# Gated cross-attention layer with a mixture of experts: Q products from split float32 operands, the last pair's softmax sums sent ahead of the K copies, the first norm on VectorE

## Chip, cores and metric

The kernel runs on one core of a Trainium2 chip. The metric is the device time of one launch in microseconds (us); the time of a kernel is the median of its runs. Engines are named as the profile names them: PE is TensorE (PEld its weight loads), DVE is VectorE, ACT is ScalarE, POOL is GpSimd, SP is SyncE, which here does nothing but issue DMAs.

## What is computed

`x` is 8 x 512 x 256 (batch elements, queries, features), the context is 8 x 1024 x 192. There are 8 heads of 64 dimensions.

```python
# cross-attention, then a mixture of experts, each added to x with a tanh gate
q = (layernorm(x) @ Wq).reshape(B, Nq, 8, 64)
k = (ctx @ Wk).reshape(B, Nc, 8, 64)
v = (ctx @ Wv).reshape(B, Nc, 8, 64)
attn = softmax(einsum('bihd,bjhd->bhij', q, k) * 64 ** -0.5, axis=-1)
out = einsum('bhij,bjhd->bihd', attn, v).reshape(B, Nq, 512) @ Wo + bo
x = x + tanh(g_xattn) * out
xf = layernorm(x)
# router: softmax of 8 logits, best 2 experts a token; expert: relu(xf @ w1.T + b1) @ w2.T + b2
# and one shared expert for all tokens
x = x + tanh(g_ffn) * (weighted experts + shared expert)
```

Everything is float32. In this kernel a float32 product is made in one of two ways: as one float32 matmul, or as three matmuls of type fp32r ("f32r"), each operand split into a high part (the value rounded to fp32r) and a low part (the value less the high part), of which high x high, high x low and low x high are summed in PSUM.

## The kernel before, in words

It is written in raw engine programs with semaphores: each engine has its own list of instructions, in the order in which Python emits them.

**Prologue.** Weights, the first `x` and the first context are loaded (SP and ACT each issue a part). The first element is normalised (statistics on DVE, the power -1/2 on POOL in `rstd_of`, a shift on DVE in `tile_shift`, scale and shift on ACT in `tile_normal`), turned by PE (`transposes`, into PSUM) and copied out by DVE (`xt_out`, into `xnT`). Context and the K and V weights are split into high parts (ACT) and low parts (DVE: `ctx_low`, `weight_low`). Then come the first Q and K products, the row maxima of the first two heads and the first V products.

**Attention.** `element(b, first, last)` stands once in every engine's program. It has four windows `w` (one for each pair of heads) of 16 steps `t` (two heads x eight blocks of 128 keys). In a step PE makes the scores of a block (`score_step`, two matmuls), ACT takes their exponential twice (`probs`, and `p_hi` rounded), POOL subtracts (`low_part`, `p_lo`), and three steps later PE multiplies with V (`pv_step`, three matmuls). The work of the next window, the next element and the one before is strewn into the steps at fixed places, given by a table at the end of the program (`T_Q`, `T_K`, `T_DEN`, `T_NORM`, `T_OUT`, `T_RSTD` ...). So `q_product` of the next pair stands in step 0 of a window, `k_product` in steps 1 and 2, and half of the steps hold a `max_scores` whose row maximum DVE takes (`row_max`).

**The border of two elements.** The last pair of an element ends inside the first window (`w` = 0) of the next. There its sums of exponentials go a long way round, in this order: DVE copies them from PSUM (`sums_out`, step 3, into `denp`); SP spreads them over the partitions with two DMAs (`spread_sums`, into `dens`); DVE takes the reciprocal (`sums`, at step `T_DEN[0]`, into `rdens`); SP stores `rdens` to DRAM, waits, and loads it back as a broadcast with two DMAs (into `denp`); POOL multiplies the pair's output `oT` with it (`norm_pair`, at step `T_NORM[0]`); PE then makes the output projection (`out_product`, four of them in steps 12 to 15), which waits for `norm_pair`. There are seven such borders. Ahead of the spread SP's list has `q_again` (two copies of Q rows) and `k_again` (two copies of K) for the pair of the next window. POOL's list also has `rstd_of` for the coming element at step `T_RSTD`.

**Experts.** After the attention come the shared expert, routing tables, 72 expert tiles and the sum of it all. The change doesn't touch this.

Of the kernel before, what the change touches and what calls it, by code (L numbers as in the profile page):

```python
# [27 lines left out]
P = 128  # L28
# [39 lines left out]
def flamingo_layer(nc, x, ctxT, g_xattn, g_ffn, Wq, Wk, Wv, Wo, bo, gate_wT, w1T, b1, w2T, b2, ws1T, bs1, ws2T,  # L68
                   bs2, out):
    ctx = ExitStack()  # L70
    with ctx:
# [27 lines left out]
        pads_i = sb("pads_i", [P, 3, P], I32)  # L99
        pads = sb("pads", [P, ROWS])  # L100
        zero_rows = sb("zero_rows", [P, D])
# [58 lines left out]
        wq = sb_a("wq", [P, DCH, INNER])  # L160
        xnT = sb_a("xnT", [P, DCH, NQ])
        xn = sb_a("xn", [P, TT, D])
        ctx_raw = xn[:].rearrange("p t d -> p (t d)")
        ctx_first = [xb[i][:].rearrange("p t d -> p (t d)") for i in (1, 2)]
# [9 lines left out]
        probs = sb_a("probs", [P, NB, NQ])  # L174
        p_lo = sb_a("p_lo", [P, NP, NQ], F32R)
        p_hi = sb_a("p_hi", [P, NP, NQ], F32R)
        oT = sb_a("oT", [P, PAIRS, NQ])
# [62 lines left out]
        q_twice, k_twice = sem("q_twice"), sem("k_twice")  # L240
        v_full, v_sb, xt_full, xt_sb = sem("v_full"), sem("v_sb"), sem("xt_full"), sem("xt_sb")
# [38 lines left out]
        def _(sp):  # L280
            def load_ctx(b):

                need(sp, xt_full, b * DCH + DCH)
                sp.dma_start(ctx_raw, ctxT[b, 0:P, :]).then_inc(ctx_in, 16)
# [51 lines left out]
            sp.dma_start(ids_dram[:, 0].rearrange("(p i) -> p i", p=P), pads[:]).then_inc(pads_out, 16)  # L336
            sp.dma_start(xn2_dram[TOKENS:, :], zero_rows[:]).then_inc(zero_out, 16)
# [36 lines left out]
            for b in range(BATCH):  # L374
                q_again(b, 1)
                k_again(b, 1)
                if b:
                    spread_sums(b - 1, PAIRS - 1)
                q_again(b, 2)
                k_again(b, 2)  # L380
                spread_sums(b, 0)
                if b:
                    x1_store(b - 1)
                q_again(b, 3)
                k_again(b, 3)
# [12 lines left out]
                spread_sums(b, PAIRS - 2)  # L398
                if b < BATCH - 2:
                    x_load(b + 2)  # L400
# [43 lines left out]
        def _(pool):  # L444
# [71 lines left out]
            def rstd2_of(b):  # L516
# [8 lines left out]
            nc.gpsimd.iota(pads_i[:], pattern=[[0, 3], [1, P]], base=TOKENS, channel_multiplier=0).then_inc(ids_const, 1)  # L525
            nc.gpsimd.iota(tile_of_i[:], pattern=[[0, 1]], base=0, channel_multiplier=1).then_inc(ids_const, 1)
            nc.gpsimd.memset(zero_rows[:], 0.0).then_inc(b_const, 1)
            nc.gpsimd.memset(ones[:].bitcast(F32), 1.0).then_inc(b_const, 1)
            nc.gpsimd.memset(earlier[:].bitcast(F32), 1.0).then_inc(b_const, 1)
            pool.wait_ge(b_const, 3)  # L530
            nc.gpsimd.affine_select(out=earlier[:], in_=earlier[:].bitcast(F32), compare_op=ALU.is_gt, fill=0.0, base=0,
                                    pattern=[[1, P]], channel_multiplier=-1).then_inc(b_const, 1)
            for b in range(BATCH):
                element(b, b == 0, b == BATCH - 1)
# [49 lines left out]
        def _(act):  # L584
# [3 lines left out]
            act.dma_start(wq[:], Wq.rearrange("(c p) n -> p c n", p=P)).then_inc(w_in, 16)  # L588
# [88 lines left out]
            def tile_normal(b, t):  # L677
                act.wait_ge(ln_shift, b + 1)
# [23 lines left out]
            for t in range(TT):  # L702
                tile_normal(0, t)
            ctx_high(0, 0)
            act.wait_ge(w_in, 16 * N_W)
            nc.scalar.copy(wk0_hi[:], w_raw[0]).then_inc(w_hi_ok, 1)
# [61 lines left out]
        def _(dve):  # L768
# [11 lines left out]
            def tile_sums(b):  # L780
                dve.wait_ge(stat, b + 1)
                need(dve, ln_shift, b)
# [245 lines left out]
            tile_shift(0)  # L1028
# [6 lines left out]

            ctx_low(0, 0)
# [26 lines left out]
            nc.vector.tensor_copy(pads[:], pads_i[:].rearrange("p a b -> p (a b)")[:, 0:ROWS]).then_inc(ids_const, 1)  # L1063
# [145 lines left out]
        def _(pe):  # L1209
# [177 lines left out]
            pe.wait_ge(w_in, 16 * N_W)  # L1387
# [122 lines left out]
T_O, T_O7, T_O0, T_SUM, T_DEN, T_NORM, T_OUT, T_RES = 4, 3, 16, 5, (7, 8), (11, 11), (12, 13, 14, 15), 14  # L1510
T_BN, T_LN, T_RSTD, T_SHIFT, T_XN, T_XT = (7, 8), 9, 10, 12, ((0, 13), (0, 14), (0, 15), (1, 0)), (3, 5)
# [56 lines left out]
```

## Time and profile before

| | |
|---|---|
| median of 3 runs | 1582.14 us (1581.3 to 1582.62) |
| the profiled execution | 1578.85 us, of which its span 1577.1 us |
| PE busy | 1468.6 us, 93% of the span |
| POOL, ACT, DVE busy | 984.7, 875.8 and 871.2 us |
| prologue | 0 to 52.7 us |
| attention, 8 elements | 52.7 to 1089.4 us |
| rest: last output, experts, sum | to 1577.1 us |

Terms of the sum below are taken from the span; what lies around it in the profiled execution is 1.75 us, and the median of the runs is 3.29 us above the profiled execution. A matmul of the profile is pipelined: its modelled duration overlaps the next one, so what it costs a busy PE is the distance from start to start, not its duration. One float32 matmul shows as two records.

### The profile page before, as it was taken

The numbers are of one execution on the slowest core, as the hardware profiler recorded it, in microseconds if no ns is written. First come the engines' busy times: TensorE is split into PE (matmuls) and PEld (weight loads), VectorE is DVE, ScalarE is ACT, GpSimd is POOL, SyncE is SP. The second block draws the span as 40 slices with busy tenths as digits, with TensorE's granted clock in tenths as the row PEclk, the third lists the DMA queues.
The fourth block names the chain that finished last, engine by engine and source line by source line (L and its number), as shares of the span: only waits on it lengthen the run. The fifth ranks groups of instructions, "written<-read, shape, count | busy, mean of one in ns | idle before, by whom it ended". The sixth has DMA issues, their size and how long they took to land. (4 is left out here: it accounts for less than half of the span.)

```text
span 1577.1 us, 21081 instructions
## 1 busy us (share of the span) xinstructions
PE 1468.6 (93%) x6137; PEld 1093.0 (69%) x6137; DVE 871.2 (55%) x1412; ACT 875.8 (56%) x1630; POOL 984.7 (62%) x861
## 2 busy tenths in 40 slices
PE   3999999999999999999999999999487999999978
PEld 1677777777777777777777777776354676776745
DVE  5667657756766776676677577655131222222244
ACT  2588768658757876866886686686021222222211
POOL 3478658668858858876886885788123666544300
PEclk8899999999999999999999999999799999999999
DMA  4112113113211311311231131125841222222173
GB/s 133 28 35 68 48 36 86 47 28 81 75 27 41 101 41 28 95 47 28 57 86 47 41 88 28 41 62 181 234 144 51 64 64 64 68 64 64 51 244 112
DMA packets 78588, 115.50 MB, mean 73 GB/s; under 512 B 19844, under 2 KB 54148, under 8 KB 78224
## 3 DMA queue, kind: packets, MB, share of 16 engines
q1 hardware_dynamic: 67632, 90.74, 20.2%
q0 software_dynamic: 8992, 18.96, 3.9%
q10 hardware_dynamic: 1856, 4.47, 1.2%
q8 instruction: 55, 0.90, 0.3%
q14 instruction: 53, 0.43, 0.1%
HBM read 62.18 MB, written 26.65 MB: 56 GB/s over the span
## 5 line engine op out<-in xcount | busy, mean ns | idle before, releaser
L485 POOL TENSOR_TENSOR p_lo<-probs,p_hi 128x512 fp32r<-128x512 f32 x512 | 664.5, 1315 | 278.8 <-ACT p_hi L643 277.4
L935 DVE TENSOR_REDUCE mcol<-psMS 128x1 fp32r<-128x1024 f32 x256 | 313.3, 1224 | 163.7 <-PE psMS L1270 160.6
L641 ACT ACTIVATE probs<-bank 128x512 f32<-128x512 f32 x512 | 307.4, 600 | 165.7 <-PE bank L1298 154.8
L643 ACT ACTIVATE p_hi<-bank 128x512 fp32r<-128x512 f32 x512 | 305.1, 596 | 0.0
L1297 PE MATMUL bank<-q,k 128*128 128x512 f32 x512 | 224.8, 439 | 0.6
L1311 PE MATMUL bank<-p_hi,v_hi 128*128 128x512 f32 x512 | 205.3, 401 | 5.0 <-POOL p_lo L485 5.0
L1298 PE MATMUL bank<-q,k 128*128 128x512 f32 x512 | 202.4, 395 | 0.0
L1313 PE MATMUL bank<-p_lo,v_hi 128*128 128x512 f32 x512 | 201.7, 394 | 0.0
L1312 PE MATMUL bank<-p_hi,v_lo 128*128 128x512 f32 x512 | 200.7, 392 | 0.0
L1270 PE MATMUL psMS<-k,q 128*128 128x512 f32 x512 | 163.2, 400 | 7.9 <-DVE mcol L935 5.6
L560 POOL DMA_INDIRECT y_dram<-ys,id_i x72 | 70.5, 979 | 115.6 <-DVE ys L1169 113.1
L1464 PE MATMUL bank<-w,xsT 128*128 x288 | 137.5, 600 | 2.5 <-DVE hid L1161 1.9
L1482 PE MATMUL bank<-w,hidT 128*128 x576 | 136.4, 380 | 1.2 <-ACT hidT L756 0.9
L1161 DVE TENSOR_TENSOR hid<-bank,b1r 128x512 f32<-128x512 f32 x72 | 49.8, 691 | 154.5 <-PE bank L1473 145.8
L1297 PEld LDWEIGHTS bank<-q,k 128*128 128x128 f32 x512 | 96.6, 189 | 38.2 <-DVE q L941 7.9
L1311 PEld LDWEIGHTS bank<-p_hi,v_hi 128*128 128x128 f32 x512 | 96.3, 188 | 36.9 <-POOL p_lo L485 16.3
L1270 PEld LDWEIGHTS psMS<-k,q 128*128 128x128 f32 x512 | 97.0, 191 | 32.8 <-issue 11.1
L756 ACT ACTIVATE hidT<-bank 128x512 f32<-128x512 f32 x72 | 43.0, 597 | 134.4 <-PE bank L1482 134.4
L1298 PEld LDWEIGHTS bank<-q,k 128*128 128x128 f32 x512 | 96.8, 189 | 24.4 <-issue 7.4
L1482 PEld LDWEIGHTS bank<-w,hidT 128*128 128x128 f32 x576 | 103.8, 190 | 13.0 <-issue 1.8
L1313 PEld LDWEIGHTS bank<-p_lo,v_hi 128*128 128x128 f32 x512 | 96.2, 188 | 22.7
L1312 PEld LDWEIGHTS bank<-p_hi,v_lo 128*128 128x128 f32 x512 | 96.5, 188 | 21.5
(182 smaller groups left out, 2152.8 us busy)
## 6 DMA issues: line engine op xcount, KB each, us to landing
k<-k SPq DMA_DIRECT2D x64, 256.0 KB, 3.5
q<-q SPq DMA_DIRECT2D x64, 128.0 KB, 2.3
denp<-rden_dram SPq DMA_DIRECT2D x64, 128.0 KB, 2.9
w<-y_dram SPq DMA_DIRECT2D x16, 512.0 KB, 8.8
xb<-in_x SPq DMA_DIRECT2D x8, 512.0 KB, 4.6
x_dram<-xb SPq DMA_DIRECT2D x8, 512.0 KB, 3.8
xn_dram<-xn SPq DMA_DIRECT2D x8, 512.0 KB, 5.1
xn2T_dram<-xn2T SPq DMA_DIRECT2D x8, 512.0 KB, 3.2
```

What stands on the lines that cost most here:

```text
L485: nc.gpsimd.tensor_tensor(p_lo[:, n % NP, :], probs[:, n % NB, :], p_hi[:, n % NP, :].bitcast(F32), ALU.subtract).then_inc(p_lo_ok, 1)
L641: nc.scalar.activation(probs[:, n % NB, :], psS[n % 2], ACT.Exp, scale=SCALE).then_inc(exp_done, 1)
L643: nc.scalar.activation(p_hi[:, n % NP, :], psS[n % 2], ACT.Exp, scale=SCALE).then_inc(p_hi_ok, 1)
L935: nc.vector.reduce_max(mcol[:, h % 2, t:t + 1], psMS[:], AX.X).then_inc(mx_done, 1)
L1270: last = nc.tensor.matmul(psM[half], q2[p % 2][e][:, 0, t * P:t * P + P], k2[p % 2][e][:, 0, KEYS * half:KEYS * half + KEYS], start=True, ...
L1297: nc.tensor.matmul(psS[n % 2], k[:, 0, cols], q[:, 0, :], start=True, stop=False)
L1298: nc.tensor.matmul(psS[n % 2], k[:, 1, cols], q[:, 1, :], start=False, stop=True).then_inc(s_full, 1)
L1311: nc.tensor.matmul(psO[h % 2][:], hi, p_hi[:, n % NP, :], start=(c == 0), stop=False)
L1312: nc.tensor.matmul(psO[h % 2][:], lo, p_hi[:, n % NP, :], start=False, stop=False)
L1313: nc.tensor.matmul(psO[h % 2][:], hi, p_lo[:, n % NP, :], start=False, stop=(c == CC - 1)).then_inc(pv_done, 1)
L1464: last = nc.tensor.matmul(psH[:], xsT[:, c, :], w12[:, bass.ds(e, 1), c * FF:c * FF + FF].rearrange("p a f -> p (a f)"), start=(c == 0), s ...
L1482: last = nc.tensor.matmul(psY[:, 0:D], hidT[:, f, :], w12[:, bass.ds(e, 1), at:at + D].rearrange("p a d -> p (a d)"), start=(f == 0), stop ...
```

## The change

The change does five things.

1. **Q products.** `wq` is loaded raw (into memory that `probs` uses later), ACT makes `wq_hi`, DVE makes the low part `wq`. `xt_out` now makes two tiles of the turned `x`, `xnT_hi` and the low part `xnT`. `q_product` has six fp32r matmuls in place of two float32 ones, the same 512 columns each.
2. **SP at a border.** `spread_sums(b - 1, 3)` stands ahead of `k_again(b, 1)`, not behind it.
3. **Table.** `T_DEN[0]` goes from step 7 to 6, `T_NORM[0]` from 11 to 10, and `T_RSTD` from 10 to 11.
4. **First norm.** For element 0 DVE normalises, four `tensor_scalar` instructions; the shift and ACT's four activations fall away for it.
5. **Memory.** `pads`, `pads_i` and `zero_rows` move into `xn`, so POOL fills them after the first transposes, and SP waits for their stores once before it overwrites them.

SP, at the border of elements 0 and 1 (k_10 and k_11 are the next pair's K tiles, q_10 and q_11 its Q tiles), before:

```order
L305 DMA q_10<-q_10 64x512
L305 DMA q_11<-q_11 64x512
L312 DMA k_10<-k_10 64x1024
L312 DMA k_11<-k_11 64x1024
L320 DMA dens<-denp 64x1x8 x2
L324 DMA rden_dram<-rdens 128x8
L327 DMA denp<-rden_dram 64x512 x2
```

SP at the same place, after:

```order
L312 DMA q_10<-q_10 64x512
L312 DMA q_11<-q_11 64x512
L327 DMA dens<-denp 64x1x8 x2
L331 DMA rden_dram<-rdens 128x8
L334 DMA denp<-rden_dram 64x512 x2
L319 DMA k_10<-k_10 64x1024
L319 DMA k_11<-k_11 64x1024
```

The five DMAs of the sums moved ahead of the two K copies.

POOL at the same border (oT<-oT,denp is `norm_pair`, rstd is `rstd_of`, p_lo is one `low_part` a step), before:

```order
L485 TENSOR_TENSOR p_lo<-probs,p_hi 128x512 x15
L464 TENSOR_SCALAR rstd<-mean 128x4
L466 TENSOR_TENSOR rstd<-rstd,minus_half 128x4
L485 TENSOR_TENSOR p_lo<-probs,p_hi 128x512
L478 TENSOR_TENSOR oT<-oT,denp 128x512
L485 TENSOR_TENSOR p_lo<-probs,p_hi 128x512 x10
```

POOL there, after:

```order
L492 TENSOR_TENSOR p_lo<-probs,p_hi 128x512 x15
L485 TENSOR_TENSOR oT<-oT,denp 128x512
L492 TENSOR_TENSOR p_lo<-probs,p_hi 128x512
L471 TENSOR_SCALAR rstd<-mean 128x4
L473 TENSOR_TENSOR rstd<-rstd,minus_half 128x4
L492 TENSOR_TENSOR p_lo<-probs,p_hi 128x512 x10
```

`norm_pair` and `rstd_of` changed places around the `low_part` of step 11.

DVE in the prologue, from the first norm to the low parts ahead of the first K product, before:

```order
L791 SCALAR_TENSOR_TENSOR shift<-mean,rstd 128x4
L925 COPY xnT<-bank 128x512 x2
L899 TENSOR_TENSOR ctx<-xb,ctx_hi 128x1024
L1034 TENSOR_TENSOR wk<-oT,wk_hi 128x512 x2
L899 TENSOR_TENSOR ctx<-xb,ctx 64x1024
```

DVE there, after:

```order
L1043 TENSOR_SCALAR xn<-xb,mean,rstd 128x256 x4
L934 CAST xnT_hi<-bank 128x512
L936 TENSOR_TENSOR xnT<-bank,xnT_hi 128x512
L934 CAST xnT_hi<-bank 128x512
L936 TENSOR_TENSOR xnT<-bank,xnT_hi 128x512
L1053 TENSOR_TENSOR wq<-probs,wq_hi 128x1024
L907 TENSOR_TENSOR ctx<-xb,ctx_hi 128x1024
L1050 TENSOR_TENSOR wk<-oT,wk_hi 128x512 x2
L907 TENSOR_TENSOR ctx<-xb,ctx 64x1024
```

Four normalising instructions, two subtractions of the turned `x` and one of `wq` came in; the shift went.

The diff, cut to its core:

```diff
-        wq = sb_a("wq", [P, DCH, INNER])
-        xnT = sb_a("xnT", [P, DCH, NQ])
+        wq = sb_a("wq", [P, DCH, INNER], F32R)
+        xnT_hi = sb_a("xnT_hi", [P, DCH, NQ], F32R)
...
+        wq_raw = probs[:, 0:DCH, :]
...
+        wq_hi = sb_a("wq_hi", [P, DCH, INNER], F32R)
+        xnT = sb_a("xnT", [P, DCH, NQ], F32R)
...
             def load_ctx(b):
                 need(sp, xt_full, b * DCH + DCH)
+                if b == 1:
+                    sp.wait_ge(pads_out, 16)
+                    sp.wait_ge(zero_out, 16)
                 sp.dma_start(ctx_raw, ctxT[b, 0:P, :]).then_inc(ctx_in, 16)
...
             for b in range(BATCH):
                 q_again(b, 1)
-                k_again(b, 1)
                 if b:
                     spread_sums(b - 1, PAIRS - 1)
+                k_again(b, 1)
                 q_again(b, 2)
...
+            pool.wait_ge(xt_full, DCH)
+            nc.gpsimd.memset(zero_rows, 0.0).then_inc(b_const, 1)
+            nc.gpsimd.iota(pads_i, pattern=[[0, 3], [1, P]], base=TOKENS, channel_multiplier=0).then_inc(ids_const, 1)
...
-            for t in range(TT):
-                tile_normal(0, t)
             ctx_high(0, 0)
             act.wait_ge(w_in, 16 * N_W)
+            nc.scalar.copy(wq_hi[:], wq_raw).then_inc(wq_hi_ok, 1)
             nc.scalar.copy(wk0_hi[:], w_raw[0]).then_inc(w_hi_ok, 1)
...
             def xt_out(b, c):
                 dve.wait_ge(xt_full, b * DCH + c + 1)
-                nc.vector.tensor_copy(xnT[:, c, :], psW[bank_of("xt", 0, c)][:]).then_inc(xt_sb, 1)
+                need(dve, q_full, b * PAIRS)
+                nc.vector.tensor_copy(xnT_hi[:, c, :], psW[bank_of("xt", 0, c)][:]).then_inc(xt_hi_ok, 1)
+                dve.wait_ge(xt_hi_ok, b * DCH + c + 1)
+                nc.vector.tensor_tensor(xnT[:, c, :], psW[bank_of("xt", 0, c)][:], xnT_hi[:, c, :].bitcast(F32), ALU.subtract
+                                        ).then_inc(xt_sb, 1)
...
             tile_sums(0)
-            tile_shift(0)
+            dve.wait_ge(ln_var, 1)
+            dve.wait_ge(ln_rstd, 2)
+            for t in range(TT):
+                nc.vector.tensor_scalar(xn[:, t, :], xb[0][:, t, :], mean[:, t, 0:1], rstd[:, t:t + 1],
+                                        ALU.subtract, ALU.mult).then_inc(xn_ok, 1)
...
+            dve.wait_ge(wq_hi_ok, 1)
+            nc.vector.tensor_tensor(wq[:], wq_raw, wq_hi[:].bitcast(F32), ALU.subtract).then_inc(wq_lo_ok, 1)
             ctx_low(0, 0)
...
             def q_product(b, p):
                 pe.wait_ge(xt_sb, b * DCH + DCH)
                 ps = job("q", p, 0, q_lo_ok, 2 * (b * PAIRS + p + 1))
+                heads = slice(p * P, p * P + P)
                 for c in range(DCH):
-                    last = nc.tensor.matmul(ps[:], wq[:, c, p * P:p * P + P], xnT[:, c, :], start=(c == 0),
-                                            stop=(c == DCH - 1))
+                    nc.tensor.matmul(ps[:], wq_hi[:, c, heads], xnT_hi[:, c, :], start=(c == 0), stop=False)
+                    nc.tensor.matmul(ps[:], wq_hi[:, c, heads], xnT[:, c, :], start=False, stop=False)
+                    last = nc.tensor.matmul(ps[:], wq[:, c, heads], xnT_hi[:, c, :], start=False, stop=(c == DCH - 1))
                 last.then_inc(q_full, 1)
...
-            pe.wait_ge(w_in, 16 * N_W)
+            pe.wait_ge(wq_lo_ok, 1)
             q_product(0, 0)
...
-T_O, T_O7, T_O0, T_SUM, T_DEN, T_NORM, T_OUT, T_RES = 4, 3, 16, 5, (7, 8), (11, 11), (12, 13, 14, 15), 14
-T_BN, T_LN, T_RSTD, T_SHIFT, T_XN, T_XT = (7, 8), 9, 10, 12, ((0, 13), (0, 14), (0, 15), (1, 0)), (3, 5)
+T_O, T_O7, T_O0, T_SUM, T_DEN, T_NORM, T_OUT, T_RES = 4, 3, 16, 5, (6, 8), (10, 11), (12, 13, 14, 15), 14
+T_BN, T_LN, T_RSTD, T_SHIFT, T_XN, T_XT = (7, 8), 9, 11, 12, ((0, 13), (0, 14), (0, 15), (1, 0)), (3, 5)
```

## Rows read from the trace of the kernel before

**Rows 1.** Stretches: from:to, length, busy us (instructions) PE, PEld, DVE, ACT, POOL, PE clock, DMA

```profile
0.00:52.70 52.70, 24.47 (x60) 14.28 (x61) 27.04 (x41) 13.45 (x22) 12.99 (x29) 0.81 0.37 100
573.80:707.30 133.50, 129.10 (x558) 99.91 (x557) 91.62 (x142) 97.34 (x181) 101.28 (x83) 1.00 0.21 56
```

**Rows 2.** PE's timeline, first window of element 2: start, length, instruction [idle before]

```profile
307.93 1.88 PE L1232 MATMUL bank<-xnT,wq 128*128 128x512 f32 x4
...
309.87 0.39 PE L1298 MATMUL bank<-q,k 128*128 128x512 f32 x1
...
312.40 0.39 PE L1243 MATMUL bank<-ctx_hi,wk_hi 128*128 128x512 f32 x1
...
313.53 0.39 PE L1297 MATMUL bank<-q,k 128*128 128x512 f32 x1
```

**Rows 3.** Waits of all engines: who waits for whom, total us, times, longest

```profile
PE bank L1284 <- POOL oT L478: 18.7, 7, 2.9
```

**Rows 4.** PE's timeline at that border, steps 11 and 12

```profile
331.57 0.39 PE L1313 MATMUL bank<-p_lo,v_hi 128*128 128x512 f32 x1
334.81 3.06 PE L1284 MATMUL bank<-wo,oT 128*128 128x256 f32 x8 [2.85 <-POOL oT L478]
```

**Rows 5.** SP's timeline at the same border

```profile
318.55 1.10 SPq L312 DMA_DIRECT2D k<-k  x2
321.35 2.21 SPq L320 DMA_DIRECT2D dens<-denp  x2
326.67 0.33 SPq L324 DMA_DIRECT2D rden_dram<-rdens  x1
328.08 1.09 SPq L327 DMA_DIRECT2D denp<-rden_dram  x2
```

**Rows 6.** DVE's timeline at the same border

```profile
320.64 0.68 DVE L951 COPY denp<-bank 64x512 f32<-64x512 f32 x1
...
323.68 0.68 DVE L941 TENSOR_TENSOR q<-bank,ident 4x512 fp32r<-4x512 f32 x1
325.31 1.22 DVE L935 TENSOR_REDUCE mcol<-psMS 128x1 fp32r<-128x1024 f32 x1 [0.95 <-PE psMS L1270]
326.45 0.19 DVE L958 RECIPROCAL rdens<-dens 128x8 f32<-128x8 f32 x1
```

**Rows 7.** POOL's timeline at the same border, steps 10 and 11

```profile
329.70 1.29 POOL L485 TENSOR_TENSOR p_lo<-probs,p_hi 128x512 fp32r<-128x512 f32 x1 [0.23 <-ACT p_hi L643]
...
333.50 1.26 POOL L478 TENSOR_TENSOR oT<-oT,denp 128x512 f32<-128x512 f32 x1
```

**Rows 8.** Tile views: from issue to landing, DMAs into dens, then out of rden_dram

```profile
DMA to landing us min/median/max: 1.6/1.8/20.8
DMA to landing us min/median/max: 1.4/2.8/4.0
```

**Rows 9.** Stretches from first output projection to next Q product, three borders (columns: rows 1)

```profile
199.81:215.49 15.68, 15.68 (x57) 12.87 (x58) 6.25 (x12) 5.21 (x11) 4.98 (x4) 0.81 0.00 1
...
469.18:483.41 14.23, 14.23 (x57) 11.82 (x58) 6.24 (x12) 5.21 (x11) 9.15 (x9) 0.90 0.01 0
602.97:615.77 12.80, 12.80 (x57) 10.78 (x58) 6.25 (x12) 5.21 (x11) 9.15 (x9) 1.00 0.01 0
```

**Rows 10.** Timeline of the prologue, all engines (the last row is a price)

```profile
12.76 2.07 ACT L681 ACTIVATE xn<-xb,shift,rstd 128x256 f32<-128x256 f32 x4 [4.70 <-DVE shift L791]
...
16.23 0.62 ACT L706 CAST wk_hi<-oT 128x512 fp32r<-128x512 f32 x1 [0.47 <-DMA wo<-in_Wo]
...
17.56 1.22 DVE L899 TENSOR_TENSOR ctx<-xb,ctx_hi 128x1024 fp32r<-128x1024 f32 x1
...
17.79 3.75 PE L1232 MATMUL bank<-xnT,wq 128*128 128x512 f32 x4 [0.88 <-DVE xnT L925]
...
22.32 1.41 DVE L906 TENSOR_TENSOR q<-bank,q 64x512 fp32r<-64x512 f32 x2 [1.09 <-ACT q L622]
...
42.51 0.34 DVE L1051 TENSOR_SCALAR tgbo<-tgbo,tg 128x256 f32<-128x256 f32 x1
```

More of the change, by code:

```diff
@@ L98, in flamingo_layer @@
         ids_i = sb("ids_i", [P, TOK_TILES, 2], I32)
-        pads_i = sb("pads_i", [P, 3, P], I32)
-        pads = sb("pads", [P, ROWS])
-        zero_rows = sb("zero_rows", [P, D])
         ids = sb("ids", [P, TOK_TILES, 2])
@@ L159, in flamingo_layer @@
         wv1 = sb_a("wv1", [P, INNER], F32R)
-        wq = sb_a("wq", [P, DCH, INNER])
-        xnT = sb_a("xnT", [P, DCH, NQ])
+        wq = sb_a("wq", [P, DCH, INNER], F32R)
+        xnT_hi = sb_a("xnT_hi", [P, DCH, NQ], F32R)
         xn = sb_a("xn", [P, TT, D])
         ctx_raw = xn[:].rearrange("p t d -> p (t d)")
+        pads_i = ctx_raw[:, 0:3 * P].bitcast(I32).rearrange("p (a b) -> p a b", b=P)
+        pads = ctx_raw[:, 3 * P:3 * P + ROWS]
+        zero_rows = ctx_raw[:, 3 * P + ROWS:3 * P + ROWS + D]
         ctx_first = [xb[i][:].rearrange("p t d -> p (t d)") for i in (1, 2)]
@@ L240, in flamingo_layer @@
         q_twice, k_twice = sem("q_twice"), sem("k_twice")
+        wq_hi_ok, wq_lo_ok, xt_hi_ok = sem("wq_hi_ok"), sem("wq_lo_ok"), sem("xt_hi_ok")
         v_full, v_sb, xt_full, xt_sb = sem("v_full"), sem("v_sb"), sem("xt_full"), sem("xt_sb")
@@ L335, in _ @@
             sp.wait_ge(b_const, 4)
-            sp.dma_start(ids_dram[:, 0].rearrange("(p i) -> p i", p=P), pads[:]).then_inc(pads_out, 16)
-            sp.dma_start(xn2_dram[TOKENS:, :], zero_rows[:]).then_inc(zero_out, 16)
+            sp.dma_start(ids_dram[:, 0].rearrange("(p i) -> p i", p=P), pads).then_inc(pads_out, 16)
+            sp.dma_start(xn2_dram[TOKENS:, :], zero_rows).then_inc(zero_out, 16)
             def x_load(b):
@@ L524, in _ @@
             nc.gpsimd.iota(ids_i[:], pattern=[[P, TOK_TILES], [YROWS, 2]], base=0, channel_multiplier=1).then_inc(ids_const, 1)
-            nc.gpsimd.iota(pads_i[:], pattern=[[0, 3], [1, P]], base=TOKENS, channel_multiplier=0).then_inc(ids_const, 1)
             nc.gpsimd.iota(tile_of_i[:], pattern=[[0, 1]], base=0, channel_multiplier=1).then_inc(ids_const, 1)
-            nc.gpsimd.memset(zero_rows[:], 0.0).then_inc(b_const, 1)
             nc.gpsimd.memset(ones[:].bitcast(F32), 1.0).then_inc(b_const, 1)
             nc.gpsimd.memset(earlier[:].bitcast(F32), 1.0).then_inc(b_const, 1)
-            pool.wait_ge(b_const, 3)
+            pool.wait_ge(b_const, 2)
             nc.gpsimd.affine_select(out=earlier[:], in_=earlier[:].bitcast(F32), compare_op=ALU.is_gt, fill=0.0, base=0,
                                     pattern=[[1, P]], channel_multiplier=-1).then_inc(b_const, 1)
+            pool.wait_ge(xt_full, DCH)
+            nc.gpsimd.memset(zero_rows, 0.0).then_inc(b_const, 1)
+            nc.gpsimd.iota(pads_i, pattern=[[0, 3], [1, P]], base=TOKENS, channel_multiplier=0).then_inc(ids_const, 1)
             for b in range(BATCH):
@@ L587, in _ @@
                 act.dma_start(w_raw[1][REST * i:REST * i + REST, :], Wk[P:DC, :]).then_inc(w_in, 16)
-            act.dma_start(wq[:], Wq.rearrange("(c p) n -> p c n", p=P)).then_inc(w_in, 16)
+            act.dma_start(wq_raw, Wq.rearrange("(c p) n -> p c n", p=P)).then_inc(w_in, 16)
             act.dma_start(gains[:, 0:1], g_xattn.partition_broadcast(P)).then_inc(small_in, 16)
@@ L677, in tile_normal @@
             def tile_normal(b, t):
-                act.wait_ge(ln_shift, b + 1)
+                act.wait_ge(ln_shift, b)
                 need(act, xt_full, b * DCH)
@@ L781, in tile_sums @@
                 dve.wait_ge(stat, b + 1)
-                need(dve, ln_shift, b)
+                need(dve, ln_shift, b - 1)
+                need(dve, xn_ok, TT * b)
                 for t in range(TT):
@@ L1062, in _ @@
             nc.vector.tensor_copy(ids[:], ids_i[:]).then_inc(d_const, 1)
-            nc.vector.tensor_copy(pads[:], pads_i[:].rearrange("p a b -> p (a b)")[:, 0:ROWS]).then_inc(ids_const, 1)
+            nc.vector.tensor_copy(pads, pads_i.rearrange("p a b -> p (a b)")[:, 0:ROWS]).then_inc(ids_const, 1)
             nc.vector.tensor_copy(tile_of[:], tile_of_i[:]).then_inc(d_const, 1)
```

## Prediction

> **What bounds the kernel now.** I read the stretches first. In the attention stage PE is busy 129.1 of the 133.5 us of an element, at a granted clock of 1.00, and the next engine, POOL, 101.3 [rows 1]. So PE sets the time there, and a microsecond that PE no longer needs comes off the end, unless another engine is late at that very place. The list of waits then tells where PE stands idle: for POOL's norm of the last pair, ahead of the output projection, 18.7 us in seven waits [rows 3], one at each border of two elements. The timelines of the border of elements 1 and 2 give the chain behind it [rows 4 to 7]. The prologue is another matter: PE is busy 24.5 of 52.7 us there, at a clock of 0.81 [rows 1]; what counts is the chain from the first norm to the first row maxima [rows 10]. The experts are untouched.
>
> **Q products.** A product of the old kind starts at 307.93; the second matmul behind it starts at 309.87 [rows 2]. Five fp32r matmuls of the same 512 columns take from 312.40 to 313.53, 0.226 us each [rows 2]; with the small gaps of the stream I count 0.23. Had there been no Q product, that second matmul would have started 0.23 after 307.93, at 308.16, so the product costs PE 309.87 - 308.16 = 1.71 us. Six fp32r matmuls cost 6 x 0.23 = 1.38, so 0.33 us are saved. Of the 32 products one lies in the prologue; 31 x 0.33 = **10.2 us**. By 0.226 it would be 31 x (1.71 - 1.36) = 10.9.
>
> The Trainium skill ("TensorE: Matmul & The Clock Gate", section "Back-to-back issue gap") has 512 columns / 2.4 GHz + 2.5 ns, 216 ns, for such a matmul; by that six take 1.30 us and the term would be 12.7. The row's 226 ns disagrees with it by a twentieth, and I stay with the row.
>
> What follows a Q product (ACT's copies, DVE's low part, the K product) is released by its end and comes 0.33 us earlier with it. DVE's second instruction in `xt_out`, about 0.7 as its copy of 512 PSUM columns [rows 6], comes twice an element, where DVE works 91.6 of 133.5 us [rows 1]: no cost. Without that cover it would be at most 7 x 2 x 0.7 = 9.8 us.
>
> **The border.** PE's last matmul ahead of the projection starts at 331.57, so PE is free for the next at 331.80, and starts it at 334.81 [rows 4]: 3.01 us lost. POOL ends `low_part` of step 10 at 330.99, does `rstd_of` and step 11's `low_part`, and only then, at 333.50, the norm, for 1.26 us [rows 7]. Two things hold PE: POOL's order, and the data.
>
> In the new order POOL may start the norm at 330.99 if the broadcast has landed. Does it? DVE has the sums at 321.32 [rows 6]. SP had issued its K copies by 319.65 and starts the spread at once, at 321.35, but its two DMAs take 2.21 us to issue behind those copies [rows 5]; DVE's reciprocal stands at 326.45, behind a row maximum [rows 6]. One step earlier in the table DVE's place is after the instruction that ends at 324.36 [rows 6]. With no K copies ahead I take for the spread the issue time of the broadcast's pair, 1.09 [rows 5]: the second DMA at 321.9, landing by the median of 1.8 [rows 8] at 323.7, in time. So the reciprocal moves from 326.45 to about 324.4 and the store from 326.67 to 324.6; the broadcast follows it by 1.41 (328.08 - 326.67 [rows 5]) at 326.0, its second DMA at 326.5; with the longest landing, 4.0 [rows 8], it is in at 330.5, ahead of 330.99. The K copies come behind it now; should they slow it by 1 us, the norm starts 0.5 late.
>
> So the norm runs from 330.99 to 332.25, and PE loses 0.45 instead of 3.01: 2.56 us a border. The last border has no `rstd_of`, and its wait is shorter, 18.7 less six of about 2.86 [rows 3, 4], 1.5 us; there I count 1.26 won, one `low_part`. Sum 6 x 2.56 + 1.26 = **16.6 us**.
>
> What else moves there: step 11's `low_part` ends at 333.5, and PE needs it two steps and a projection later, near 337. `rstd_of` ends 1.3 us behind that, about 334.8; DVE's shift of step 12 needs it, and DVE is there only after the first projection, about 334. The K copies are issued some 8 us later than now, at 327 instead of 318.55 [rows 5], and land near 331; the scores that need them stand at the start of the next window, near 349. SP's next entry, the Q copies of that window, is not ready before. None of these costs; without their slack `rstd_of` would cost 7 x 0.8, some 5 us.
>
> **The clock at borders.** From the first projection to the next window's Q product PE takes 15.68 us at the first border and 14.23 at the third, at clocks of 0.81 and 0.90, but 12.80 at the fourth, at 1.00, with the same instructions [rows 9]: PE falls to 1.2 GHz for a while behind the stall. Three of the seven borders show it (the second, that of rows 4, is the one between), with 2.9, 1.6 and 1.4 us more, **5.9 us**. With a stall of 0.45 I expect no fall, so all of it comes back. Should the clock still fall, this term is nothing.
>
> **Prologue.** ACT's first norm takes 2.07 us from 12.76 [rows 10]. Four DVE instructions of that shape cost at most 4 x 0.34 = 1.4, a little less when pipelined [rows 10]: turned `x` comes some 0.9 us earlier. Against it DVE has, ahead of the first K product, two subtractions of 0.7 and that of `wq`, 128x1024, 1.22 us by its like [rows 10], with an estimated 0.1 us of waits on itself: 2.7. Net 1.8 us. The weights are there at 16.23, which ACT waits for [rows 10], so `wq_hi` is done at about 17.3, ahead of DVE. The first Q product then starts at about 19.3, not 17.79. DVE had 1.09 us of slack ahead of `q_low` [rows 10], which absorbs a part: if PE runs at 2.4 GHz, 0.7 us are left on the way to the first row maximum. But the old first Q product took 3.75 us against 1.88 later [rows 2, 10], so PE was at 1.2 GHz then; if it stays there for the Q and both K products (ten matmuls, 0.2 us more each) and the first maxima (0.5), it is 3.2. Ends: a gain of 1 us, if the clock's rise and fall merely move, and a loss of 5, if the low clock also lasts longer at the prologue's end. I take a loss of **2.0 us**, between 0.7 and 3.2.
>
> **Sum.** 1577.1 - 10.2 - 16.6 - 5.9 + 2.0 = 1546.4 us of span. The profiled execution has 1.75 us around it, and the median of the runs lies 3.29 above that: 1546.4 + 5.0 = **1551.4 us**, 1.9% less.
>
> **Rivals.**
>
> *The border stall stays.* If the spread, or the broadcast with the K copies behind it, lands late, POOL stands at step 10 waiting, and step 11's `low_part` queues behind it. Against it: the landings above, with 0.5 us to spare at the worst. For it: a spread has once taken 20.8 us, behind the weight loads at the end [rows 8]. With stall and clock as now the time is 1582.1 - 10.2 + 2.0 = 1573.9; with half of both kept, about 1563.
>
> *The Q term is given back.* PE gains 0.33 us a window but waits for another engine in the same window. For it: 31 small gains are easily lost. Against it: POOL, the next engine, has 32 us to spare in an element [rows 1]. Then 1551.4 + 10.2 = 1561.6.
>
> *The slow prologue.* The gap between turning `x` and the first Q product grows by 2.4 us, and PE stays at 1.2 GHz through the whole prologue: 5 us lost instead of 2, so 1554.4. For it: 0.81 is the clock of the prologue already [rows 1]. Against it: that stretch is largely DVE's, whatever PE's clock.
>
> The Trainium skill ("TensorE: Matmul & The Clock Gate", section "Part 1: The HAM clock gate") says that the throttled state is the default and that activity releases it, which speaks for this rival; the 0.81 agrees.
>
> *Slower than before.* DVE now waits for `dens` at step 6, and behind that wait stands the row maximum of step 7, without which PE's `max_scores` stops and the scores behind it. DVE's place comes 3.0 us after the sums (324.36 - 321.32), and the next row maximum has 0.95 us of slack [rows 6]. Each microsecond beyond some 4.0 costs one at each of seven borders. To eat up the 30.7 us the landing would have to come 4.0 + 30.7 / 7 = 8.4 us after the sums every time; from there on it decides. At 10 us: 1582.1 + 7 x 1.6 = 1593. Against it stands the median of 1.8 [rows 8].
>
> *Not what it says.* That six fp32r matmuls are no cheaper than the old product would need 1.71 / 6 = 0.285 us each; the K products beside it, of the same kind and form, show 0.226 [rows 2].
>
> **Chances.** Forecast 0.76 (1545 to 1557), stall kept in part or whole 0.12, Q term given back 0.06, slow prologue 0.03, slower 0.03. The low end takes 10.9 for the Q term, the whole stall (6 x 3.01 + 1.7 = 19.8), 5.9 for the clock and a gain of 1 in the prologue: 1544.5, so 1545. The high end takes in the lost Q term, 1562. About 0.2%, 3 us, is what a measurement of this kernel can tell from no change. Only the last case is slower, and within 0.2% lies little but a kept stall with a slow prologue. So faster 0.95, same 0.02, slower 0.03.
>
> **What would show it.** In the profile after: 1.38 us of PE for a Q product in every window; PE's wait for the norm under 0.6 us at all seven borders, with the reciprocal about 3 us after the sums; no half clock between the prologue and the last element's end; the first row maximum 0.7 to 3.2 us later. I am wrong if POOL's norm stands behind an idle wait for a DMA, if PE shows new waits in steps 0 to 3 or 12 to 15, or if DVE idles ahead of the reciprocal.

## The result, and the profile after

| | before | after |
|---|---|---|
| median of the runs beside each other | 1581.72 us | 1555.72 us (4 runs each) |
| the profiled execution, its span | 1578.85, 1577.1 us | 1554.85, 1553.3 us |

The ratio is 0.984, with an interval of 0.9815 to 0.9864: 26.0 us less. The span is 23.8 us shorter, where the prediction's sum had 30.7.

The page of the kernel after: the span, the busy time of each engine, and the granted clock in 40 slices. A slice is 39 us long, so a fall of the clock of a few us doesn't show in it: the kernel before has the same row of digits.

```profile
span 1553.3 us, 21241 instructions
...
PE 1453.4 (94%) x6201; PEld 1101.4 (71%) x6201; DVE 893.3 (58%) x1432; ACT 875.5 (56%) x1627; POOL 986.9 (64%) x861
...
PEclk8899999999999999999999999999799999999999
```

PE is still the bound. Cut into stretches, the two spans differ as follows (a window goes from its first score matmul to the first one of the next window):

| stretch | measured | predicted |
|---|---|---|
| prologue, to the start of the score loop (52.71, now 55.17) | +2.46 | +2.0 |
| the seven windows with a border in them | -24.6 | -24.8 |
| the other windows of the attention | -1.0 | -7.9 |
| last output, experts, sum | -0.7 | 0 |
| all | -23.8 | -30.7 |

The predicted -24.8 is the stall (16.6), the clock (5.9) and 7 x 0.33 for the Q products; -7.9 is 24 x 0.33. So the border gave what was forecast, and nearly all that is missing lies in the windows without a border. The four windows of element 3 show where. These are stretches of the kernel before, with the columns of [rows 1]: border window, second, third, fourth.

```profile
439.99:482.06 42.07, 39.20 (x165) 31.00 (x164) 24.49 (x42) 25.05 (x46) 26.33 (x24) 0.96 0.10 26
482.06:509.74 27.68, 27.40 (x114) 20.76 (x113) 18.54 (x27) 23.96 (x45) 24.15 (x22) 1.00 0.22 58
509.74:538.66 28.92, 28.84 (x129) 22.24 (x128) 20.07 (x22) 24.21 (x46) 23.71 (x19) 1.00 0.40 110
538.66:573.80 35.14, 34.72 (x154) 27.07 (x154) 28.91 (x51) 24.38 (x47) 26.95 (x20) 1.00 0.18 46
```

And these of the kernel after:

```profile
432.76:470.53 37.77, 37.44 (x167) 30.32 (x166) 25.77 (x42) 25.16 (x46) 26.52 (x24) 1.00 0.12 29
470.53:497.89 27.36, 27.08 (x117) 21.13 (x115) 18.29 (x27) 23.83 (x45) 24.18 (x22) 1.00 0.22 59
497.89:527.08 29.19, 28.50 (x131) 22.59 (x130) 21.28 (x24) 24.20 (x46) 23.72 (x19) 1.00 0.38 109
527.08:562.29 35.21, 34.43 (x156) 27.44 (x156) 29.00 (x51) 24.38 (x47) 27.09 (x20) 1.00 0.18 47
```

The border window is 4.30 us shorter and at full clock. The second window is 0.32 shorter, as the Q product promised. The third is 0.27 *longer*, although PE is busy 0.34 less in it; the fourth is 0.07 longer, with PE busy 0.29 less. PE has its gain in both and then waits it away. The list of waits of the kernel after (columns as in [rows 3]) names three waits of seven times each ("issue": the profile names no releaser):

```profile
PE bank L1317 <- DVE q L953: 4.9, 7, 0.7
...
PE bank L1263 <- issue: 2.6, 7, 0.4
PE bank L1304 <- POOL oT L485: 2.3, 7, 0.3
```

The last one answers to [rows 3]: 18.7 us have become 2.3. The first two are new. PE's timeline shows them, and the Q product between them:

```profile
384.58 0.50 PE L1317 MATMUL bank<-q,k 128*128 128x512 f32 x1 [0.69 <-DVE q L953]
...
398.20 0.40 PE L1251 MATMUL bank<-xnT_hi,wq_hi 128*128 128x512 f32 x1
...
399.58 0.39 PE L1317 MATMUL bank<-q,k 128*128 128x512 f32 x1
...
401.75 0.47 PE L1263 MATMUL bank<-ctx_hi,wk_hi 128*128 128x512 f32 x1 [0.38 <-issue]
```

The Q product takes 399.58 - 398.20 = 1.38 us, where [rows 2] had 1.71. But the K product behind it then waits 0.38, and in the third window a score matmul waits 0.69 for the row of maxima (`q`, L953). The border of elements 1 and 2 after the change, all engines, with SP, DVE and POOL as in [rows 5 to 7]:

```profile
317.36 0.68 DVE L963 COPY denp<-bank 64x512 f32<-64x512 f32 x1
...
318.07 1.13 SPq L327 DMA_DIRECT2D dens<-denp  x2
...
321.00 0.18 DVE L970 RECIPROCAL rdens<-dens 128x8 f32<-128x8 f32 x1
...
322.62 1.09 SPq L334 DMA_DIRECT2D denp<-rden_dram  x2
...
327.66 1.28 POOL L485 TENSOR_TENSOR oT<-oT,denp 128x512 f32<-128x512 f32 x1
```

The reciprocal stands 321.00 - 318.04 = 3.0 us behind the sums (5.1 before), and POOL's norm runs straight behind step 10's `low_part`, without an idle wait for data. The granted clock of the whole attention is 1.00, where it was 0.99.

### The profile page after: what moved, and what is told of

Its sections match the earlier page's. It is cut to its first block and busy times, and to the rows that moved or that the text cites. A ratio compares the mean times of both kernels' runs of the same rounds, so it can differ in the third digit from the quotient of the medians.

```text
span 1553.3 us, 21241 instructions
## 1 busy us (share of the span) xinstructions
PE 1453.4 (94%) x6201; PEld 1101.4 (71%) x6201; DVE 893.3 (58%) x1432; ACT 875.5 (56%) x1627; POOL 986.9 (64%) x861
## 5 line engine op out<-in xcount | busy, mean ns | idle before, releaser
L1317 PE MATMUL bank<-q,k 128*128 128x512 f32 x512 | 211.9, 414 | 4.9 <-DVE q L953 4.9
L1331 PE MATMUL bank<-p_hi,v_hi 128*128 128x512 f32 x512 | 204.6, 400 | 5.0 <-POOL p_lo L492 5.0
L1318 PE MATMUL bank<-q,k 128*128 128x512 f32 x512 | 202.2, 395 | 0.0
L1331 PEld LDWEIGHTS bank<-p_hi,v_hi 128*128 128x128 f32 x512 | 96.1, 188 | 37.1 <-POOL p_lo L492 16.5
```

Of the source, the lines that this page charges most:

```text
L1317: nc.tensor.matmul(psS[n % 2], k[:, 0, cols], q[:, 0, :], start=True, stop=False)
L1318: nc.tensor.matmul(psS[n % 2], k[:, 1, cols], q[:, 1, :], start=False, stop=True).then_inc(s_full, 1)
L1331: nc.tensor.matmul(psO[h % 2][:], hi, p_hi[:, n % NP, :], start=(c == 0), stop=False)
```

## Experiments

All ratios are to the kernel before, run beside it; times are medians.

| kernel | us | ratio, interval |
|---|---|---|
| `border_only` | 1557.25 | 0.9869 (0.9836 to 0.9902) |
| `sp_back` | 1555.61 | 0.9856 (0.9824 to 0.9889) |
| `table_back` | 1581.96 | 1.0005 (0.9987 to 1.0024) |
| `xt_late` | 1551.01 | 0.9822 (0.9787 to 0.9857) |
| `ctx_split` | 1552.53 | 0.9837 (0.9806 to 0.9868) |
| `norm9` | 1547.54 | 0.9792 (0.9768 to 0.9816) |
| `res_moved` | 1558.42 | 0.9855 (0.9828 to 0.9882) |
| `best` | 1551.27 | 0.9808 (0.9783 to 0.9834) |
| `best2` | 1539.25 | 0.9750 (0.9720 to 0.9780) |
| `after_again`, the change beside `best2` | 1555.72 | 0.9848 (0.9819 to 0.9876) |

`before_xt_twice` and `norm_act` ran once each (1581.50 and 1555.42 us); only their traces are used.

**The border part alone: `border_only`.** The kernel before, with SP's new order and the three entries of the table, nothing else.

> The kernel before with only the border part of the change: the spread of the last pair's sums ahead of the K copies, and the three table entries. Theory A (the parts add up; what the change fell short by is VectorE work of the Q part): the seven border windows get shorter by 2.5 us each (1.2 at the last) plus 5.9 us of clock at the first three, 22.5 us in all, so about 1559 us against 1582; the third window of each element stays at 28.9 us and the prologue at 52.7. Rival B (part of the miss comes from the border part, for instance from the K copies that come later): less than 19 us, and longer windows elsewhere.

Measured: the seven border windows lose 22.4 us in sum, and its third window of element 3 is 28.92 long, exactly that of before. The prologue missed the expectation: it is 50.21 us long, not 52.7, although nothing in its program was changed. The border part alone makes 1580.76 - 1557.25 = 23.5 us, nearly the whole result. Within the attention the profiles leave the Q products 1014.33 - 1011.06 = 3.3 us, not 10.2.

**Which half of the border part: `sp_back` and `table_back`.** Each is the kernel after with one half undone.

```diff
 # sp_back, SP's program
+                k_again(b, 1)
...
-                k_again(b, 1)
 # table_back
-T_O, T_O7, T_O0, T_SUM, T_DEN, T_NORM, ... = 4, 3, 16, 5, (6, 8), (10, 11), ...
+T_O, T_O7, T_O0, T_SUM, T_DEN, T_NORM, ... = 4, 3, 16, 5, (7, 8), (11, 11), ...
-T_BN, T_LN, T_RSTD, ... = (7, 8), 9, 11, ...
+T_BN, T_LN, T_RSTD, ... = (7, 8), 9, 10, ...
```

> The changed kernel with SyncE's order undone: K copies ahead of the spread again, the table entries kept. If the order on SyncE carries the border's gain: PE's wait for the norm grows from 0.33 us to 1 us or more at each border and the clock may fall, 5 to 20 us slower than the changed kernel. If the table carries it (VectorE's reciprocal one step earlier, GpSimd's norm ahead of the other power): the sums still land by the step where the norm stands, since the broadcast landed 1.0 to 1.7 us ahead of it after the change and the spread behind K copies lands up to 1.1 us later; then within 2 us of the changed kernel.

> The changed kernel with the three table entries undone (reciprocal at step 7, norm at step 11 behind the other power at 10), SyncE's order kept. If the table carries the border's gain: GpSimd's norm again ends 2.9 us after PE is free at six borders, 16 us slower than the changed kernel plus up to 6 us where the clock falls. If SyncE's order carries it: within 3 us of the changed kernel.

Measured: with the K copies ahead of the spread again, the time and PE's wait are those of the kernel after. The list of waits of `sp_back`:

```profile
PE bank L1304 <- POOL oT L485: 2.3, 7, 0.3
```

and its SP and DVE at the same border:

```profile
316.17 1.25 SPq L327 DMA_DIRECT2D dens<-denp  x2
...
319.08 0.18 DVE L970 RECIPROCAL rdens<-dens 128x8 f32<-128x8 f32 x1
```

Two DMAs behind K copies were issued in 1.25 us here, not 2.21 as in [rows 5], and the reciprocal stands 2.9 us behind them, as in the kernel after (321.00 - 318.07). With the table back the whole gain is gone, and six borders show the half clock again. Its list of waits:

```profile
PE bank L1304 <- POOL oT L485: 18.8, 7, 2.9
```

So the table's order, the reciprocal one step earlier and the norm ahead of `rstd_of` and step 11's `low_part`, carries the whole border; SP's order carries nothing that can be measured. No run moves one of these entries alone. The trace of the kernel before speaks for POOL's part: the second broadcast DMA of that border was issued at 328.58 and landed 2.8 us later, at 331.4. That is 2.1 ahead of the norm (333.50), and only 0.4 behind the end of step 10's `low_part` (330.99), so without the earlier reciprocal the moved norm would, by this landing, have waited some 0.4 us; by those of the other borders 0.4 to 1.0.

`table_back` is also the rest of the change by itself (split Q products, first norm on DVE, SP's order), and that is worth nothing that can be told: 1.0005. How often the clock falls behind the stall differs from profile to profile, with waits of the same length: at three borders before, at two in `before_xt_twice`, at six here.

**The third window: `xt_late` and `before_xt_twice`.** Theory: the second instruction of `xt_out` at step 5 makes the row of maxima of step 6 late, and PE waits for it. Rival: the wait comes with the shorter Q product, as PE merely arrives earlier. In DVE's timeline of the kernel after, the two instructions and the row stand back to back:

```profile
382.52 0.69 DVE L934 CAST xnT_hi<-bank 128x512 fp32r<-128x512 f32 x1
383.25 0.69 DVE L936 TENSOR_TENSOR xnT<-bank,xnT_hi 128x512 fp32r<-128x512 f32 x1
383.86 0.67 DVE L953 TENSOR_TENSOR q<-bank,ident 4x512 fp32r<-4x512 f32 x1
```

`xt_late` moves DVE's half of the second turn from step 5 to step 6, behind the row. `before_xt_twice` adds the cost alone to the kernel before, with its old Q products: each copy of the turned `x` is made a second time, into a tile that nothing reads.

```diff
 # xt_late, DVE's program
-                        if w == 2 and t in T_XT and not last:
-                            xt_out(b + 1, T_XT.index(t))
+                        if w == 2 and t in T_XT_OUT and not last:
+                            xt_out(b + 1, T_XT_OUT.index(t))
+T_XT_OUT = (3, 6)
 # before_xt_twice
+                nc.vector.tensor_copy(xnT_2[:, c, :], psW[bank_of("xt", 0, c)][:]).then_inc(xt_2_ok, 1)
+                dve.wait_ge(xt_2_ok, b * DCH + c + 1)
```

> The changed kernel with VectorE's second copy-out of the turned x one step later (step 6, behind the row of maxima, not step 5 ahead of it). Theory A (the second instruction of that copy-out holds up the row of maxima, for which the scores of step 8 wait 0.69 us, seven times): that wait goes, the third window falls from 29.2 to 28.6 us, 4.2 us faster, about 1551.5. Rival C (the third window is longer because of the products themselves): window and wait stay, same time.

> The kernel before, with float32 Q products, in which VectorE copies each half of the turned x out of PSUM twice (the first copy to a tile that nobody reads, with a wait on itself, as in the changed kernel). It measures the disputed cost by itself. Theory A: the third window of elements 0 to 6 grows from 28.9 to 29.5 us, with a wait of 0.69 us of PE for the row of maxima at step 8; the other windows stay. Rival C (the fp32r products make that window longer): it stays at 28.9.

Measured: the wait of `xt_late` is gone, and its third window of element 3 is 0.95 us shorter:

```profile
498.21:526.45 28.24, 28.24 (x132) 22.70 (x130) 21.28 (x24) 24.21 (x46) 23.73 (x19) 1.00 0.40 113
```

PE is busy throughout. In `before_xt_twice` the third window grows from 28.92 to 29.65, and PE's timeline has the same wait, seven times:

```profile
388.73 0.50 PE L1301 MATMUL bank<-q,k 128*128 128x512 f32 x1 [0.81 <-DVE q L945]
```

There the Q products are the old ones, so the rival falls: the second instruction by itself costs 0.73 us an element.

**The fourth window: `ctx_split`, `norm9`, `res_moved`.** What does the K product at 401.75 wait for? DVE's timeline of the kernel after has `ctx_low` (L907) ending just ahead of it:

```profile
398.49 3.16 DVE L907 TENSOR_TENSOR ctx<-xn,ctx 64x1024 fp32r<-64x1024 f32 x1
401.68 1.41 DVE L914 TENSOR_TENSOR q<-bank,q 64x512 fp32r<-64x512 f32 x2
```

In the prologue the same instruction takes 1.22 us. What runs beside it here is POOL's residual, L479:

```profile
394.42 3.79 POOL L492 TENSOR_TENSOR p_lo<-probs,p_hi 128x512 fp32r<-128x512 f32 x3
398.18 2.39 POOL L479 TENSOR_TENSOR xb<-xb,tgbo 128x1024 f32<-128x1024 f32 x1
400.52 4.78 POOL L492 TENSOR_TENSOR p_lo<-probs,p_hi 128x512 fp32r<-128x512 f32 x3
```

The residual ends at 400.57, and `ctx_low` 1.1 us later, as if it had done nothing until then. The three `low_part` that follow the residual take 4.78 us, not 3.79: POOL pays about 1 us in its turn. The two engines seem to go one after the other. The Trainium skill ("SBUF — State Buffer", section "Who interferes with whom") has just such a pair: "A DVE instruction with two SBUF inputs contends with a GpSimd instruction that reads SBUF", and calls what the two share an exclusive lock. The trace agrees: `ctx_low` reads two SBUF tiles and is held; `xt_out`'s subtraction, with one operand in PSUM, keeps its 0.69 us.

The first attempt cut `ctx_low` in two halves of 512 columns, so that the first K products need the first half only (on top of `xt_late`); `norm9` is that kernel with one more entry moved.

```diff
 # ctx_split: ctx_low in halves, and each K product waits for its own
+                for h in range(i + 1):
+                    cols = slice(512 * h, 512 * h + 512) if i else slice(0, NC)
...
-                pe.wait_ge(ctx_lo_ok, 2 * b + 2)
+                pe.wait_ge(ctx_lo_ok, 3 * b + 2 + half)
 # norm9, in addition: T_NORM
-(10, 11)
+(9, 11)
```

> As the run with the later copy-out, and besides VectorE makes the low part of the next context's last 64 rows in two halves of 512 columns, and each K product waits for its half alone. Theory A, second part (in the fourth window the shorter Q product is given back because the K product then waits for that low part, 3.15 us long at the window's start): PE's wait of 0.38 us there goes, the fourth window falls from 35.2 to 34.9 us, 2.3 us faster than the run with the later copy-out alone. Rival D (it waits for VectorE's low part of Q, behind that one in its queue): the wait stays.

> As the run with the split, and the norm at a border one step earlier still (step 9). The broadcast is there 0.9 to 1.6 us before GpSimd ends step 10's low part, so GpSimd would wait idle for it after step 9 and then make the norm while PE is still in step 11. If nothing else is late: PE's last 0.33 us of waiting go, 0.45 us a border, 3 us in all, some 1546 us. Rival E (step 10's low part comes 1.3 us later, and the exponentials and PE wait for it): border windows no shorter than 37.8 us.

Measured: `ctx_split` missed, and in part for the reason of its rival D. The first K product (of the two halves of the keys) starts without a wait now, but the second one waits 0.65 us for DVE's `q_low` (L917), which has to free the PSUM bank that it shares with the Q product, and which stands behind both halves in DVE's list. The fourth window of element 3 grew to 35.53.

```profile
401.98 0.47 PE L1266 MATMUL bank<-ctx_hi,wk_hi 128*128 128x512 f32 x1 [0.65 <-DVE q L917]
```

In the kernel after it is not `q_low` that the K product waits for: that one ends at 403.09 there, after the K product has started. The view of line L909 (durations in ns, least, median, most):

```profile
L909 DVE TENSOR_TENSOR ctx<-xn,ctx x14: 1778/2195/2644, 139.6 to 915.0; 64x512 fp32r<-64x512 f32 x14
```

Each half takes 2.2 us, 0.69 in the prologue; the two at this place take 4.31 together, where the whole took 3.16. Two short instructions are held twice. `norm9` did what it was meant to: with POOL's norm one step earlier PE's 0.33 us wait at the border is gone, and the border window of element 3 is 37.17 long.

The second attempt takes the other side away: POOL's residual is put elsewhere, in `res_moved` at step 6 of the fourth window (kernel after, nothing else).

```diff
-                        if w == 2 and t == T_RES:
+                        if w == 3 and t == T_RES:
 # and T_RES from 14 to 6
```

> The changed kernel with GpSimd's residual sum (128x1024, 2.4 us) moved from step 14 of the third window to step 6 of the fourth. New theory for the fourth window (the split run made PE's wait longer, 0.65 us): VectorE's low part of the context, which reads two SBUF operands, makes no headway while GpSimd's residual runs; it ends 1.1 us after that one, at which the first K product of the next element starts. If so, that low part falls from 3.15 us to 2.0 or less, PE's 0.38 us wait for it goes, the fourth window falls from 35.2 to 34.9 us or less, and the 0.3 to 0.5 us waits for GpSimd's low part beside it shrink: 2 to 5 us faster than the changed kernel in all. If the low part is slow by itself (64 rows, types): it stays at 3.15 us and so does the wait. The third window stays at 29.2 (VectorE's second copy-out is still there).

Measured: the mechanism holds and the place is bad. In the view of L907, `ctx_low` falls from 3.15 to 2.06 us

```profile
L907 DVE TENSOR_TENSOR ctx<-xn,ctx x7: 2050/2057/2059, 141.9 to 920.7; 64x1024 fp32r<-64x1024 f32 x7
```

and the K product's wait is gone. But POOL has no room in the fourth window: its 2.4 us make `low_part` late there, PE waits at L1331 and L1274 (0.48 and 0.84 us in element 3, where the kernel after has none and 0.40), and the window is 35.85 long. `best` puts `xt_late`, the norm at step 9 and this place for the residual together:

> The changed kernel with three moves: VectorE's second copy-out of the turned x at step 6, the border's norm at step 9, the residual sum in the fourth window. Gains should add up: third window 28.2 us, border windows 37.2, fourth window 34.9 or less: 4.2 + 4.2 + 2.3 or more below the changed kernel, some 1544 us. If moves collide (GpSimd late in the fourth window), the fourth window stays at 35.2 and it is some 1547.

Measured: 1551.27 us, no better than `xt_late` by itself, with the same fault as `res_moved`, a fourth window of 35.80.

**A version that beats both: `best2`.** `xt_late`, the norm at step 9, and the residual in the third window, at step 1 instead of 14.

```diff
-..., T_NORM, T_OUT, T_RES = ..., (10, 11), (12, 13, 14, 15), 14
+..., T_NORM, T_OUT, T_RES = ..., (9, 11), (12, 13, 14, 15), 1
+T_XT_OUT = (3, 6)
```

> As the run of the three moves, with the residual sum in step 1 of the third window, where GpSimd stands idle some 0.9 us a step and VectorE reads no two SBUF operands, not in the fourth window, where it made PE wait for GpSimd. If the collision of the residual with VectorE's low part of the context is all that gives the fourth window's 0.33 us back, and step 1 is a free place: that low part at 2.0 us, the fourth window 34.9 us (35.2 with the residual at step 14, 35.8 in the run before), the third 28.2 to 28.6, the borders 37.2; some 1544 us. If GpSimd doesn't catch up from the 2.4 us: the third window grows to 29 or more, some 1549.

> The changed kernel itself, on the same chip beside the run above: about 1555.7 us, 26 us below the kernel before.

Measured: 1539.25 us beside 1555.72 for the change as it was and 1579.64 for the kernel before. The windows of element 3:

```profile
425.09:462.30 37.21, 37.21 (x167) 30.40 (x166) 25.81 (x42) 25.16 (x46) 25.73 (x24) 1.00 0.11 29
462.30:489.66 27.36, 27.07 (x116) 21.11 (x115) 18.30 (x27) 23.84 (x45) 24.93 (x23) 1.00 0.22 59
489.66:517.93 28.27, 28.27 (x132) 22.68 (x130) 21.30 (x24) 24.23 (x46) 25.98 (x20) 1.00 0.40 113
517.93:552.47 34.54, 34.14 (x157) 27.53 (x155) 27.84 (x51) 24.35 (x46) 24.73 (x19) 1.00 0.18 47
```

All three faults are gone: 0.56, 0.92 and 0.67 us less than the kernel after in the border, third and fourth window, 2.15 in this element. The fourth window is 0.60 shorter than that of the kernel before, more than the 0.33 of a Q product. The kernel before had paid for the slow `ctx_low` too: in the fourth window of element 2 its K product starts at 409.20, 0.1 us behind the end of `ctx_low`, though PE was free at 408.99. The norm at step 9 isn't safe at every border: in elements 4 and 5 it stands waiting for the broadcast, 1.35 and 1.62 us, and those border windows are 37.81 and 38.07 us long, no shorter than in the kernel after.

**The first norm: `norm_act`.** The kernel after with the first norm on ACT again, as before.

```diff
-                nc.vector.tensor_scalar(xn[:, t, :], xb[0][:, t, :], mean[:, t, 0:1], rstd[:, t:t + 1],
-                                        ALU.subtract, ALU.mult).then_inc(xn_ok, 1)
+            tile_shift(0)
 # and on ACT
+            for t in range(TT):
+                tile_normal(0, t)
```

> The changed kernel with the first norm on ScalarE again. If VectorE's queue sets the prologue: VectorE's first copy of the turned x starts 0.5 us later (16.1 against 15.6), and with it the first Q product and the first maxima. If the weights' arrival sets it (16.5 us, then the high part of wq): the first Q product stays at 19.55.

Measured: the first copy of turned `x` starts at 16.11 instead of 15.62, the first Q product at 20.03 instead of 19.55, and PE's first scores for the row maxima at 30.45 instead of 29.90. So the norm on DVE is worth 0.5 us up to the first Q product. Behind it the profiles scatter by more than that: the first row maximum starts between 29.13 (`sp_back`) and 31.36 us (`xt_late`) with the norm on DVE, and at 31.20 here. The prologue of the kernel after, all engines:

```profile
12.66 1.70 DVE L1043 TENSOR_SCALAR xn<-xb,mean,rstd 128x256 f32<-128x256 f32 x4 [4.99 <-POOL rstd L473]
...
15.62 0.69 DVE L934 CAST xnT_hi<-bank 128x512 fp32r<-128x512 f32 x1 [1.27 <-PE bank L1243]
...
18.28 1.22 DVE L1053 TENSOR_TENSOR wq<-probs,wq_hi 128x1024 fp32r<-128x1024 f32 x1
...
19.55 0.80 PE L1251 MATMUL bank<-xnT_hi,wq_hi 128*128 128x512 f32 x1 [3.11 <-DVE wq L1053]
20.14 0.63 PE L1252 MATMUL bank<-xnT,wq_hi 128*128 128x512 f32 x1
20.57 0.63 PE L1253 MATMUL bank<-xnT_hi,wq 128*128 128x512 f32 x1
```

## Why the prediction was right and where it was wrong

**The border held.** Forecast: 2.56 us a border with the norm behind step 10's `low_part`, a stall of 0.45 left, and no fall of the clock. Measured: a stall of 0.33 at all seven borders, no half clock there, and 24.6 us in place of 24.8. `table_back` shows stall and clock loss return together when the table's order does. The size of the clock term has some luck in it: 5.9 is the loss of the three falls in one profile, and other profiles with the same stall have two or six.

**SP's part of it was wrong.** Of "Two things hold PE: POOL's order, and the data" the first was right. The reason given for the data was not: that the two spread DMAs take 2.21 us to issue "behind those copies". `sp_back` keeps the K copies ahead and loses nothing. The issue time of one border had been read as the price of a queue. Nor did the data hold PE in the kernel before, where they had landed 2.1 us ahead of the norm; POOL's order did. DVE's place for the reciprocal, which the prediction also named, would have been worth some 0.4 to 1.0 us a border in the new order, by the landings; it was not run apart.

**The price of a Q product held, its worth did not.** 1.71 became 1.38 us, as worked out. The 216 ns that the Trainium skill ("TensorE: Matmul & The Clock Gate", section "Back-to-back issue gap") has for a single matmul of this width would have given 1.30, and the trace, with 0.23 a matmul, disagrees with it as the row had. In the second windows the 0.33 us reach the end. In the fourth they are given back: the K product comes to `ctx_low` before it is done. This is the rival "the Q term is given back", true in one window of four, and for the reason that it names, another engine in the same window: not the average load of POOL, which the prediction set against it, but one instruction of DVE held up by one of POOL. The prediction had named this as a sign that it is wrong: a new wait of PE in steps 0 to 3, here 0.38 us at the K product of step 1.

**"No cost" for `xt_out`'s second instruction was the step that failed.** It was argued from DVE's 91.6 of 133.5 us, an average. At step 5 the row of maxima stood right behind it, and PE was waiting for that row: the third windows are 0.60 us longer than forecast, 7 x 0.60 = 4.2 us. The bound given for lost cover, 9.8, was the right kind of number: the turn at step 3 is covered, that at step 5 isn't.

These two steps make up most of the 6.9 us that the span lacks: the eight third windows give 4.0 less than forecast, the eight fourth windows 3.4 less, the first window of element 0 gives 0.4 less and the second windows 0.9 more. Of the 3.4, 0.9 lie in the last element, whose one wait for POOL's `low_part` was 1.36 long instead of 0.49; why it was is open.

**The prologue.** +2.46 for a forecast of +2.0 is inside its bounds, but one pair of profiles doesn't measure it: the old prologue took 50.21 us in `border_only`, and the new one between 53.30 and 57.89 in the other profiles. What does hold in them: the four norms on DVE took 1.70 us, where "at most 1.4" was read from a `TENSOR_SCALAR` with one scalar operand fewer, so turned `x` came 0.48 earlier (16.10 to 15.62), not 0.9. And the Q and K products ran at 1.2 GHz, 0.43 us apart, which is the prediction's dearer case for that stretch. The first row maximum came 2.4 us later (28.21 to 30.64), within the 0.7 to 3.2 of the forecast.

**The total.** 1555.72 lies in the range, 4.3 us above the forecast of 1551.4, and only 1.3 below the 1557 of the forecast's own case. That it is no further off is in part luck: the sum missed 6.9 us of span, but added 3.29 for the distance of the median from the profiled execution, which in the kernel after is 0.87. The border gave nearly the whole result; of the 10.2 - 2.0 us that the sum has for the Q products and the prologue, `table_back` shows nothing.

## What to carry to other kernels

An instruction added to an engine that is idle a third of the time is still not free: look at what stands behind it in that engine's order, and at who waits for that, at the very step. A gain on the bounding engine must be followed to its next wait in the same window, since a wait of nothing before may just have been hidden by the time that is now saved. And a VectorE instruction with two SBUF operands should be priced from a place where GpSimd is as busy as it will be there, not from the prologue.

## What was not expected of the hardware

- VectorE held by GpSimd: 64x1024 took 1.22 us alone, 2.06 beside POOL's `low_part` and 3.15 beside its residual; cut into halves, 2.2 each instead of 0.69. That one waits for the whole instruction of the other is read from the ends of the two and from these sizes; it was not measured apart from the kernel.
- The prologue varies with the clock. With the same prologue in the program, the score loop started between 53.30 (`best2`) and 57.89 us (`best`) in the profiles. `best2` and `xt_late` (57.88) both have the Q and K products at 0.43 us a matmul; they part behind that. In `best2` the matmuls of the V products are 0.23 us apart from 47.2 us on, in `xt_late` still 0.43 up to 59.2. Why PE's clock rises later in one than in the other stays open. So a microsecond of prologue can't be read from one profile.
